# Row blocks transposed as f32, split into f16 halves out of PSUM

**Profile.** One profiled execution on the slowest core, in us unless ns is written; L12 is line 12 of the kernel. 1 busy time (PEld: TensorE's weight loads), 2 busy tenths in 40 slices (PEclk: granted clock), 3 DMA queues, 4 the chain that ended last, 5 costly groups with the idle time before them and its releaser, 6 DMA issues.

```text
span 264.2 us, 4574 instructions; the slowest of 8 cores (259.3 to 264.2 us)
## 1 busy us (share of the span) xinstructions
PE 214.9 (81%) x1748; PEld 121.2 (46%) x1748; DVE 187.3 (71%) x308; ACT 160.1 (61%) x267; POOL 103.0 (39%) x91
## 2 busy tenths in 40 slices
PE   1476796896899956969858898897968989999995
PEld 1344454665565423434335543343547544444441
DVE  5566879988699799576976887789896576234231
ACT  2559779975878932454654987597646863233220
POOL 2326735886338672331770530028933600000000
PEclk9999656557599995999968999999989999999999
DMA  6930422420044502830645380337444000100001
GB/s 126 285 84 2 160 83 79 161 81 2 0 161 159 161 0 38 309 134 0 231 138 189 84 307 8 97 107 258 175 174 147 2 1 2 40 0 2 0 0 40
DMA packets 9357, 26.63 MB, mean 101 GB/s; under 512 B 2406, under 2 KB 2662, under 8 KB 9336
## 3 DMA queue, kind: packets, MB, share of 16 engines
q1 hardware_dynamic: 8904, 26.31, 30.5%
q10 hardware_dynamic: 432, 0.04, 0.1%
HBM read 25.82 MB, written 0.52 MB: 100 GB/s over the span
## 4 chain that ended last, share of the span: by engine, by line
PE 43%; DVE 29%; ACT 16%; issue 6%; POOL 2%; DMA 2%; SPq 0%; ACTq 0%; DVEq 0%; POOLq 0%
PE pM L1333 18%; PE pO L1333 8%; DVE qst L816 5%; DVE w_big L783 4%; ACT w_big L482 4%; DVE acc L931 3%; ACT p L531 3%; PE pM L1323 3%; PE pT L1239 3%; ACT p_hi L528 3%; PE pT L1354 2%; PE pR L1251 2%; PE pM L1344 2%; DMA x<-in_x 2%; DVE bn L766 2%
## 5 line engine op out<-in xcount | busy, mean ns | idle before, releaser
L1333 PE MATMUL pM<-w_big,hid 128*128 128x512 f16 x360 | 91.2, 399 | 0.9 <-ACT y L564 0.4
L408 POOL TENSOR_TENSOR p_lo<-p,p_hi 128x512 f16<-128x512 f32 x44 | 56.2, 1288 | 47.5 <-ACT p L531 47.3
L1333 PEld LDWEIGHTS pM<-w_big,hid 128*128 128x128 f16 x360 | 34.5, 102 | 38.9 <-issue 5.9
L783 DVE SCALAR_TENSOR_TENSOR w_big<-stage,w_big 128x1024 f16<-128x1024 f32 x27 | 39.3, 1469 | 2.4 <-ACT w_big L482 2.2
L1239 PE MATMUL pT<-ident,qst 128*128 128x128 f16 x128 | 18.5, 259 | 23.8 <-DVE qT L800 9.6
L482 ACT ACTIVATE w_big<-stage 128x1024 f16<-128x1024 f32 x32 | 33.4, 1066 | 2.6 <-DMA stage<-in_weights 2.6
L528 ACT ACTIVATE p_hi<-pK 128x512 f16<-128x512 f32 x44 | 27.0, 614 | 11.0 <-PE pK L1278 4.9
L816 DVE TENSOR_REDUCE qst<-pR 128x2 f16<-128x512 f32 (+1 forms) x48 | 29.2, 645 | 6.3 <-PE pR L1259 3.5
L531 ACT ACTIVATE p<-pK 128x512 f32<-128x512 f32 x44 | 27.2, 619 | 0.0
L396 POOL TENSOR_TENSOR stage<-stage,wscale 128x1024 f32<-128x1024 f32 x8 | 16.8, 2100 | 23.4 <-ACT w_out L482 9.7
L1239 PEld LDWEIGHTS pT<-ident,qst 128*128 128x128 f16 x128 | 10.0, 109 | 34.6 <-DVE qst L816 16.3
(11 more groups left out here) (163 smaller groups left out, 377.3 us busy)
## 6 DMA issues: line engine op xcount, KB each, us to landing
stage<-in_weights SPq DMA_DIRECT2D x47, 512.0 KB, 3.9
x<-in_x SPq DMA_DIRECT2D x2, 256.0 KB, 5.4
out<-x SPq DMA_DIRECT2D x2, 256.0 KB, 2.0
sel<-in_sel SPq DMA_DIRECT2D x1, 320.0 KB, 9.5
ctx<-in_ctx SPq DMA_DIRECT2D x1, 128.0 KB, 2.7
ident<-in_ident ACTq DMA_DIRECT2D x1, 32.0 KB, 2.8
big_ident<-in_big_ident SPq DMA_DIRECT2D x1, 32.0 KB, 7.9
mask_row<-in_mask_row SPq DMA_DIRECT2D x1, 32.0 KB, 7.5
```

The lines of the kernel that those rows point to most:

```text
L408: pool.tensor_tensor(p_lo[:, u % P_SLOTS], p32[:, u % RAW_SLOTS], p_hi[:, u % P_SLOTS], ALU.subtract).then_inc(plo_ok, 1)
L783: dve.scalar_tensor_tensor(weight_half(n, 1), stage[:, n % W_SLOTS], W_SCALE, weight_half(n, 0), ALU.mult, ALU.subtract).then_inc(w_ok[n % ...
L1333: ins = pe.matmul(to[:, 0:w.shape[-1]], cols[:, p, k, :], w[:, q, k, :], start=(first and k == 0 and i == 0), stop=(last and k == KC - 1 a ...
```

**Starting point.**

| | before |
|---|---|
| median of 3 runs | 275.85 us |
| span of the profiled execution, core 0 (eight cores: 259.3 to 264.2) | 264.2 us |
| TensorE matmuls, busy | 214.9 us (81%) |
| VectorE, busy | 187.3 us (71%) |
| ScalarE, busy | 160.1 us (61%) |
| GpSimd, busy | 103.0 us (39%) |
| chain of waits by engine | PE 43%, DVE 29%, ACT 16%, issue 6% |

**Computes.**

```python
# x (8, 256, 512), ctx (8, 256, 128), all f32
x = x + tanh(g_xattn[0]) * attention(layernorm(x), ctx, ctx)          # 32 query heads of 16, 8 key heads
n = layernorm(x)
gates = two largest of softmax(n @ router_w + router_b), normalised, else 0
combined = sum_e gates[e] * gelu(n @ expert_w[e] + expert_b[e])       # 8 experts, 512x512 each
x = x + tanh(g_ffn[0]) * (combined @ out_w + out_b)
x = x + tanh(g_xattn[1]) * (causal_attention(layernorm(x) @ Wq.T, ctx @ Wkv.T) @ Wout.T)  # 16 heads of 32
n = layernorm(x)
x = x + tanh(g_ffn[1]) * ((silu(n @ gate.T) * (n @ up.T)) @ down.T)   # 2048 inner columns
```

**Change tried.** The f16 pair `rows` is gone. TensorE transposes the f32 rows themselves, in four f32 transposes by an f32 identity, into the same PSUM bank seen as f32 (`pT32`). ScalarE then writes the high half out of PSUM straight to its place, and VectorE the low half, PSUM less the high half. The bank is given back by VectorE's instruction. The attention output gets a tile of its own (`o32`) instead of a strided view, the f32 identity is one more small load (64 KB), and the places of these instructions and of a few weight splits in the engines' programs are moved. Cut to its core:

```diff
-    rows = sb("rows", [P, 2, E], F16)
+    ident32 = sb("ident32", [P, P], F32)
+    o32 = sb("o32", [P, E], F32)
...
-    o32 = oall1[:, :, 0:D1]
...
-    pT = ps("pT", [P, 2 * E], F16)
+    with ExitStack() as early:
+        pT = ps("pT", [P, 2 * E], F16, early)
+    pT32 = ps("pT32", [P, KC, P], F32)
...
-    split_at(("mix", 1), 33, 34, 35, 36)
+    split_at(("mix", 1), 33, 34)
+    split_at(("turn", 6), 35, 36)
...
+                    sp.dma_start(ident32[:, :], a["ident32"]).then_inc(ident32_in, 16)
...
             # ScalarE
-            def rows_high(name, src, scale=1.0):
-
-                k = ROWS_AT[name]
-                if k >= 1:
-                    act.wait_ge(t_done, T_AT[ROWS_ORDER[k - 1]] + 1)
-                act.activation(rows_like(0, src), src, ACT.Copy, scale=scale).then_inc(rows_hi, 1)
-
-            def hid_high(k):
-                act.wait_ge(xn_ok, k + 1)
-                rows_high(("hid", k), xn[:, norm_input(k), :], X_SCALE)
-
-            def turned_out(name, dst):
+            def high_rows(name, dst, scale=1.0):
+
                 turned(name)
-                src = pT[:, :].rearrange("p (a k t) -> p a k t", a=2, t=P)
-                for part, ok in enumerate((t_half, t_out)):
-                    act.activation(dst[:, part], src[:, part], ACT.Copy).then_inc(ok, 1)
+                act.activation(dst[:, 0], pT32[:, :, :], ACT.Copy, scale=scale).then_inc(t_half, 1)
 
             def hid_out(k):
-                turned_out(("hid", k), hid[:, norm_input(k)])
+                high_rows(("hid", k), hid[:, norm_input(k)], X_SCALE)
 
             def com_out(name):
-                turned_out(name, com[:, :, :, :])
+                high_rows(name, com[:, :, :, :])
 
             def h_out(st, m):
-                turned_out(("h", st, m), hT[:, :, KC * m:KC * m + KC, :])
+                high_rows(("h", st, m), hT[:, :, KC * m:KC * m + KC, :])
...
             # VectorE
-            def rows_low(name, src):
-                dve.wait_ge(rows_hi, ROWS_AT[name] + 1)
-                dve.tensor_tensor(rows_like(1, src), src, rows_like(0, src), ALU.subtract).then_inc(rows_lo, 1)
+            def low_rows(name, dst, scale=1.0):
+                dve.wait_ge(t_half, ROWS_AT[name] + 1)
+                dve.scalar_tensor_tensor(dst[:, 1], pT32[:, :, :], scale, dst[:, 0],
+                                         ALU.mult, ALU.subtract).then_inc(t_out, 1)
 
             def hid_low(k):
-                dve.wait_ge(rows_hi, ROWS_AT["hid", k] + 1)
-                dve.scalar_tensor_tensor(rows[:, 1], xn[:, norm_input(k), :], X_SCALE, rows[:, 0],
-                                         ALU.mult, ALU.subtract).then_inc(rows_lo, 1)
+                low_rows(("hid", k), hid[:, norm_input(k)], X_SCALE)
+
+            def com_low(name):
+                low_rows(name, com[:, :, :, :])
+
+            def h_low(st, m):
+                low_rows(("h", st, m), hT[:, :, KC * m:KC * m + KC, :])
...
-                dve.wait_ge(th_ok, FM * st + m + 1)
+                k = FM * st + m
+                dve.wait_ge(th_ok, k + 1)
+                if k >= 1:
+                    product_read(dve, ("up", (k - 1) // FM, (k - 1) % FM))
...
-                    dve.wait_ge(rows_lo, ROWS_AT["h", (k - 1) // FM, (k - 1) % FM] + 1)
+                    dve.wait_ge(t_done, T_AT["h", (k - 1) // FM, (k - 1) % FM] + 1)
...
             # VectorE, program order from the end of row block 0's second attention
-            rows_low(("att", 0), o32)
             accumulate(1, 4)
             accumulate(1, 5)
             accumulate(1, 6)
+            com_low(("att", 0))
             accumulate(1, 7)
-            rows_low(("mix", 1), acc[:, 1, :])
+            splits("expert", 1, 6)
             update(("out", 0))
             statistics(5)
+            com_low(("mix", 1))
             normalise(5)
+            splits("expert", 1, 7)
             hid_low(5)
-            splits("expert", 1, 6)
-            splits("expert", 1, 7)
             update(("mix", 1))
             statistics(6)
             normalise(6)
             gated_a(0, 0)
-            hid_low(6)
             gated_b(0, 0)
             splits("mix", 1)
-            h_low(0, 0)
+            hid_low(6)
+            splits("turn", 6)
             gated_a(0, 1)
             splits("gate", 0, 0)
             q1_low(1)
+            h_low(0, 0)
...
             # VectorE, the last four inner blocks
-                gated(1, m)
-                h_low(1, m)
+                gated_a(1, m)
+                if m >= 1:
+                    h_low(1, m - 1)
+                gated_b(1, m)
+            h_low(1, FM - 1)
             last_update(1)
...
             # TensorE, turn_rows(name)
-                pe.wait_ge(rows_lo, ROWS_AT[name] + 1)
-                to = turn_bank(name)
-                for part in range(2):
-                    for k in range(KC):
-                        ins = pe.transpose(to[:, (part * KC + k) * P:(part * KC + k + 1) * P],
-                                           rows[:, part, k * P:(k + 1) * P], ident[:, :])
+                kind, st = name[0], name[1]
+                if kind == "hid":
+                    pe.wait_ge(xn_ok, st + 1)
+                    src = xn[:, norm_input(st), :]
+                elif kind == "mix":
+                    pe.wait_ge(acc_ok, NE * (st + 1))
+                    src = acc[:, st, :]
+                elif kind == "att":
+                    pe.wait_ge(o32_ok, st + 1)
+                    src = o32[:, :]
+                else:
+                    product_read(pe, ("up", st, name[2]))
+                    src = h32
+                turn_bank(name)
+                for k in range(KC):
+                    ins = pe.transpose(pT32[:, k, :], src[:, k * P:(k + 1) * P], ident32[:, :])
```

More of the change, by code:

```diff
@@ L255, in build @@
     q1_zero, q1_const, q1_hi, q1_dup = (sem(n) for n in ("q1_zero", "q1_const", "q1_hi", "q1_dup"))
-    rows_hi, rows_lo = sem("rows_hi"), sem("rows_lo")
+    ident32_in = sem("ident32_in")
     bias_zero, bias_hi_ok, bias_ok, rw_hi, rw_ok = (sem(n) for n in (
@@ L275, in bank @@
         return pM[M_AT[name] % 2]
-    def rows_like(part, src):
-        return rows[:, part] if len(src.shape) == 2 else rows[:, part].rearrange("p (h d) -> p h d", d=src.shape[2])
     def product_read(engine, name):
@@ L592, in q1_high @@
                 product_high(("q", st), q1[:, st, :, 0:D1], Q1_SCALE / (X_SCALE * W_SCALE), q1_hi)
[L594 to L600, removed]
             def gate_tanh(st, m):
@@ L607, in gate_tanh @@
                 act.activation(th, bank(("gate", st, m))[:, :], ACT.Tanh, scale=0.5 / (X_SCALE * W_SCALE)).then_inc(th_ok, 1)
-            def h_high(st, m):
-                product_read(act, ("up", st, m))
-                rows_high(("h", st, m), h32)
             act.wait_ge(wscale_ok, 1)
@@ L654, in _ @@
                     act.activation(rw[:, 0], rw_raw[:, :, :], ACT.Copy, scale=W_SCALE).then_inc(rw_hi, 1)
-                if i == FIRST_EXPERT - 2:
-                    hid_high(2)
                 if i == FIRST_EXPERT - 1:
@@ L663, in _ @@
                 splits("step", i)
-                if i == UNITS0 + 1:
-                    hid_high(3)
                 if i == UNITS0:
@@ L675, in _ @@
             gelu(0, 7)
-            mix_high(0)
             com_out(("mix", 0))
@@ L681, in _ @@
             splits("expert", 1, 0)
-            hid_high(4)
             gelu(1, 1)
@@ L702, in _ @@
                 splits("slot", 0, s)
-            att_high(0)
             raw_gelu(1, 5)
@@ L708, in _ @@
             splits("expert", 1, 6)
-            mix_high(1)
+            com_out(("mix", 1))
             splits("expert", 1, 7)
-            com_out(("mix", 1))
-            hid_high(5)
             hid_out(5)
@@ L715, in _ @@
             gate_tanh(0, 0)
-            hid_high(6)
             splits("mix", 1)
             hid_out(6)
-            h_high(0, 0)
+            splits("turn", 6)
             gate_tanh(0, 1)
@@ L729, in _ @@
                         exps(n0 + s - 3, c)
+                        if s == 4 and c == 0:
+                            h_out(0, 1)
                 if 0 <= s - 2 < 2:
                     q2_out(n0 + s - 2)
-                if s == 1:
-                    h_high(0, 1)
                 if s == 2:
                     gate_tanh(0, 2)
[L736 to L739, removed]
                 if s == 6:
@@ L743, in _ @@
                 splits("slot", 1, s)
-            att_high(1)
+            com_out(("att", 1))
             splits("tail", 1)
-            com_out(("att", 1))
-            h_high(0, 3)
             h_out(0, 3)
-            hid_high(7)
             hid_out(7)
@@ L752, in _ @@
                 gate_tanh(1, m)
-                h_high(1, m)
-                h_out(1, m)
+                if m >= 1:
+                    h_out(1, m - 1)
+            h_out(1, FM - 1)
         @block.vector
@@ L850, in divide1 @@
                 dve.wait_ge(rec1_ok, st + 1)
```

(34 more changed lines are left out.)

**Effect.** Faster: a run takes 7.5% less time than it did.

| | before | after |
|---|---|---|
| first comparison, median of 5 runs | 275.85 us (274.77 to 276.59) | 270.01 us (254.27 to 271.68) |
| repeated comparison on one chip | 264.9 us (262.9 to 266.4) | 255.6 us (254.4 to 255.8) |
| ratio of the repeated comparison | | 0.965 (0.958 to 0.973) |
| span of the profiled execution | 264.2 us | 252.3 us |

The first comparison gave a ratio of 0.925 (0.915 to 0.935), which is too much. Some executions of any of these kernels take 8 to 17 us more at a lower granted TensorE clock (those of the changed kernel above 270 us had 0.79 to 0.84 on the cores that were late); they are left out of every ratio and of the later times, and all five of the kernel before in the first comparison were most likely of that kind, since it took 266.0 and 264.9 us in the two later ones.

A forecast was written before the change was run, and what follows sets the result against it. No single engine bounds the kernel until the last fifth, where TensorE does alone. From 275.85 us, -4.5 - 2.5 - 1.5 + 1 = -7.5 us gives 268.5 us, range 263 to 275.5.

The forecast's parts named there:

- -4.5 - 2.5 us between 145 and 196 us: Between 145 and 196 us: 4.5 us from two passes into `rows` on the path, 2.5 us from ScalarE's freed time.
- The earlier turns give perhaps 1.5 us: The four turns before 145 us: perhaps 1.5 us more gain.
- The f32 transposes, -1.6 to +3.2 us, counted +1: Seven turns of the full tail: four f32 transposes take 0.23 to 0.92 us against 0.46 for eight f16; counted +1 us.
- 18 turns free some 21 us of ScalarE: All 18 turns: ScalarE keeps one pass of about 0.63 us instead of three, freeing some 21 us.
- The way to the other side that the prediction named: Quarter-rate f32 transposes add 8 us; the single bank, freed late by VectorE, delays attention queries: 279 us; slower by over 1%: 0.11.

The follow-up runs named there:

- the experiment: Changed kernel with unneeded ScalarE and VectorE passes in their old places, both PSUM copies on ScalarE, TensorE waiting for neither pass: 265.90 us, ratio 1.005.

**Why the prediction was right in its direction and wrong in its time.**

**The outcome and its main cause.** The change takes the kernel from 264.9 to 255.6 us on one chip (ratio 0.965, 0.958 to 0.973). The main cause is that VectorE no longer makes the low half ahead of each transpose. There it first idled for ScalarE's high half, its pass pushed back all that stood behind it, and TensorE waited for it. With ScalarE's old load put back alone the kernel took 258.3 us (ratio 0.971 to the kernel before beside it). With VectorE's pass put back into its old place as well (and the copies out of PSUM back on ScalarE, which gives the bank back) it took 265.9 us (ratio 1.005), the time of before, though TensorE waited for none of these passes. With TensorE waiting for VectorE's pass too it took 269.6 to 271.4 us, and with everything of the old way in the new program order 270.2 us. So of the some 14 us between the old way and the new one in the same program order, VectorE's pass ahead of the turn makes about 12: some 8 by its place and some 4 to 5 by TensorE's wait for it. ScalarE's freed load makes 2 to 3 at most, and TensorE's wait for ScalarE's pass 0.75 us, which is within the spread of the runs.

Where the trace shows the mechanism, from the normalised row block of the fourth turn to the low half of the second attention's queries, it is 10.1 to 10.2 us with VectorE's pass ahead of the turn and 7.0 us without, on each of the eight cores of every kernel. Over the whole stage ahead of the second attention the place makes 4.6 us (median of eight cores), of 7.4 us that the change gains there over the kernel before. Another 4.2 us of the place lie in the last attention; there the run does not tell VectorE's pass from ScalarE's copy that gives the bank back. That part is no gain over the kernel before, whose last attention takes 28.4 us in its own order, 28.3 after. It is what the old passes cost in the new order: the program order that came with the change gains nothing by itself, with the old passes it took 270.2 against 266.0 us, so that some 14 us of gain show as 9.3.

**"268.5 us, range 263 to 275.5."** Wrong, and the first step that failed is the base. The sum was taken from 275.85 us, the first measurement of the kernel before, but that kernel takes 264.9 to 266.0 us in the later comparisons. The profile had the sign of it: its span was 264.2 us, 11.7 us below the timed runs, while a run of the changed kernel at 254.27 us has a span of 252.3 us, 2 us apart. From 264.9 us the same sum of 7.5 us would have given 257.4 us, against 255.6 measured. That it is only 1.8 us short is luck, since its terms missed both ways.

**"-4.5 - 2.5 us between 145 and 196 us", for the two passes into `rows` on the chain and for ScalarE's freed time.** Too much. The 4.5 us of passes did leave the chain, but between the low halves of the two row blocks' queries (132.5 to 183.4 us before, 125.3 to 173.2 after) only 3.0 us came of it (by the medians of eight cores 3.0 to 4.1, in the change's two profiles). With the passes gone, the chain has a 4.45 us wait for a weight piece and its splits in their place. Shares of a chain were taken as gains, without asking what ends next.

**"The earlier turns give perhaps 1.5 us", the four ahead of 145 us.** Here is the larger miss of the sum. They gave 7.0 us in the traces (landmarks at 59.4 and 132.5 us before, 59.2 and 125.3 after); with the first four turns alone made the new way, and the rest the old, the kernel took 262.1 us against 270.2 us with all of them the old way, 8.1 us less. The prediction priced a turn by its passes, 1.3 us. It did not look at what VectorE had behind its pass: two accumulations of the experts' sum that slid under GpSimd's passes and took 4.92 us, where after the change they take 0.74 and 1.78, then the queries' low half, then TensorE busy 1.38 of 5 us and a granted clock of 0.50 in the 5 us that followed. That place makes 3.1 of the 7.0 us, the turn of the mixed experts ahead of it 1.8; the remaining 2 stay open.

**"The f32 transposes, -1.6 to +3.2 us, counted +1", over the seven turns of the full tail.** Zero. Four f32 transposes take 0.44 us on the chain, 110 ns each, and eight f16 ones 0.45 us: half the rate of each, half as many. With all old passes and waits the tail takes 48.8 us by either kind.

**"18 turns free some 21 us of ScalarE."** Right in size (160.1 to 141.1 us, 19 us) and worth 3 us at most: 258.3 against 255.6 us, or ratios of 0.971 and 0.965 whose intervals overlap. The way to the other side that the prediction named, a single bank that VectorE gives back late, was seen: TensorE waits 4.7 us around the last attention for VectorE's low half of `hT` (3.8 of them at its start). It did not outweigh the rest, but it fits that this attention gained nothing: 28.3 against 28.4 us (medians of eight cores).

**What to carry to other kernels.**

Of an operation that two engines make one after the other ahead of a third, ask what each engine in the pair has behind it; a pass that stalls an in-order engine costs it the idle time and whatever the work behind slides into. Putting back each pass without its wait, and then the wait, tells the two apart. And before a sum is taken from a timed median, compare it with the profiled span: a gap of 12 us, where the changed kernel has 2, was the sign that the base had to be measured again.

**What the runs showed of the hardware.**

- Four f32 transposes of 128x128 take 0.44 us in a row and eight f16 ones 0.45 us at a granted clock of 1.00; a single f32 one shows 273 ns and its weight load 141 ns, against 219 and 98 ns.
- VectorE's accumulation of 128x512 f32 from two SBUF operands takes 0.74 to 0.75 us alone and about 2.5 us beside a GpSimd pass over SBUF (two in 4.92 us, in the kernel before and again in the experiment). The low half from SBUF took up to 2.01 us in the kernel before; the one from PSUM took 0.67 to 0.69 us each time in the repeated run of the change.
